# Three small product-and-remainder steps moved from GpSimd to VectorE, with one operand in PSUM

**Profiler page.** The page is one execution under the profiler, slowest core; times in us unless marked ns, Lnnn a source line. Parts: engine busy times, 40 slices in busy tenths (PEclk is TensorE's granted clock), DMA queues, the critical chain, the costliest instruction groups (busy, mean ns, idle before and its releaser), DMA issues.

```text
span 291.1 us, 3044 instructions; the slowest of 8 cores (283.9 to 291.1 us)
## 1 busy us (share of the span) xinstructions
PE 262.4 (90%) x932; PEld 173.7 (60%) x932; DVE 228.4 (78%) x160; ACT 208.5 (72%) x229; POOL 250.9 (86%) x90
## 2 busy tenths in 40 slices
PE   0096499999989999999999997999999999999895
PEld 0042137476565858585858584766767676767574
DVE  0261399997599798799997699989797799994761
ACT  3062389696796969497969497888877798878613
POOL 5787019999999999999999999999999999989800
PEclk9998759999999999999999999999999999999999
DMA  5799799939439981899977908999849279600000
GB/s 136 151 235 213 182 206 224 202 78 229 98 71 216 243 176 45 164 238 229 244 160 134 224 19 135 221 257 244 196 91 222 50 112 213 160 0 2 0 0 0
DMA packets 22289, 43.80 MB, mean 150 GB/s; under 512 B 13665, under 2 KB 14322, under 8 KB 18434
## 3 DMA queue, kind: packets, MB, share of 16 engines
q1 hardware_dynamic: 20034, 41.00, 64.6%
q10 hardware_dynamic: 1216, 1.56, 2.2%
q0 software_dynamic: 1024, 1.05, 2.0%
HBM read 40.19 MB, written 2.10 MB: 145 GB/s over the span
## 4 chain that ended last, share of the span: by engine, by line
PE 29%; issue 27%; POOL 26%; DVE 8%; ACT 4%; another core or an unknown queue 3%; DMA 2%; ACTq 0%; DVEq 0%; POOLq 0%
POOL zl L310 21%; PE y L848 9%; PE y L785 7%; PE y L854 6%; PE y L826 3%; POOL rows L301 3%; ACT zh L507 2%; DMA z<-in_w 2%; DVE z L688 2%; PE y L834 2%; DVE zl L694 2%; DVE z L632 1%; POOL zql L338 1%; POOL zq L328 1%
## 5 line engine op out<-in xcount | busy, mean ns | idle before, releaser
L310 POOL TENSOR_TENSOR zl<-z,zh 128x2048 fp32r<-128x2048 f32 x46 | 210.3, 4597 | 14.3 <-ACT zh L507 14.1
L688 DVE TENSOR_TENSOR z<-topA,xrot 128x2048 f32<-128x2048 f32 x48 | 109.4, 2278 | 0.3 <-POOL zl L310 0.3
L507 ACT ACTIVATE zh<-z 128x2048 fp32r<-128x2048 f32 x48 | 90.1, 1907 | 4.1 <-DVE z L688 4.1
L490 ACT ACTIVATE topA<-y,cols 32x512 f32<-32x512 f32 (+1 forms) x96 | 62.3, 649 | 23.0 <-PE y L804 13.2
L848 PE MATMUL y<-zh,w1h 128*128 128x512 f32 x192 | 75.3, 392 | 0.0
L848 PE MATMUL y<-zh,w1l 128*128 128x512 f32 x192 | 74.8, 389 | 0.0
L785 PE MATMUL y<-z,w 128*128 128x512 f32 x128 | 62.9, 635 | 6.8 <-DVE z L632 4.4
L854 PE MATMUL y<-zl,w1h 128*128 128x512 f32 x192 | 58.4, 426 | 4.3 <-POOL zl L310 3.9
L854 PEld LDWEIGHTS y<-zl,w1h 128*128 128x128 f32 x192 | 35.4, 188 | 20.6 <-POOL zl L310 7.1
L785 PEld LDWEIGHTS y<-z,w 128*128 128x128 f32 x128 | 25.4, 202 | 34.3 <-issue 27.6
L848 PEld LDWEIGHTS y<-zh,w1h 128*128 128x128 f32 x192 | 36.2, 189 | 8.1 <-issue 0.5
(11 more groups left out here) (62 smaller groups left out, 161.3 us busy)
## 6 DMA issues: line engine op xcount, KB each, us to landing
xrot<-x_rows SPq DMA_DIRECT2D x120, 256.0 KB, 6.5
xoth<-x_rows SPq DMA_DIRECT2D x56, 64.0 KB
x_rows<-rows SPq DMA_DIRECT2D x31, 64.0 KB, 6.1
zps<-zqh SPq DMA_DIRECT2D x12, 64.0 KB, 2.0
z<-in_w ACTq DMA_DIRECT2D x1, 640.0 KB, 5.7
rows<-in_table,table_rows POOLq DMA_INDIRECT x32, 5.7
z<-in_w SPq DMA_DIRECT2D x1, 512.0 KB
xlow<-x_rows SPq DMA_DIRECT2D x8, 64.0 KB, 4.7
```

Of the source, the lines that this page charges most:

```text
L310: nc.gpsimd.tensor_tensor(zl[:, i, :, :], z[:, i, :, :], zh[:, i, :, :].bitcast(F32), ALU.subtract).then_inc(z_low[i], 1)
L490: nc.scalar.activation(left[dst:dst + n, i, :], l0_out(t)[DIRECT + h:DIRECT + h + n, :], ACT.Relu, bias=bias0[DIRECT + h:DIRECT + h + n, : ...
L507: nc.scalar.activation(zh[:, i, :, :], z[:, i, :, :], ACT.Copy).then_inc(z_high[i], 1)
L688: nc.vector.tensor_tensor(z[:, i, :, :], hidden, x, ALU.mult).then_inc(z_made[i], 1)
```

**Starting point.**

| | before |
|---|---|
| median of 3 runs (lowest to highest) | 294.6 us (294.56 to 307.96) |
| span of the profiled execution, slowest core (all cores) | 291.1 us (283.9 to 291.1) |
| TensorE (PE) busy | 262.4 us, 90% |
| GpSimd (POOL) busy | 250.9 us, 86% |
| VectorE (DVE) busy | 228.4 us, 78% |
| ScalarE (ACT) busy | 208.5 us, 72% |
| product `zq` on POOL, 3 of them | 1.27 us each |
| remainder `zql` on POOL, 3 of them | 1.31 us each |
| gather on POOL, 32 of them | 0.99 us each |
| transfer to `zps`, from issue to landing | 2.0 us |
| granted TensorE clock, slowest core, mean | 0.977 of full speed |

**Computes.**

```python
z = jnp.einsum('bhd,bfd->bhfd', hidden, x).reshape(B, hidden.shape[1] * F, D)
y = jnp.einsum('bcd,oc->bod', z, w) + b[None, :, None]
y = jax.nn.relu(y)
if i != n_layers - 1:
    hidden, direct = (y[:, :size // 2, :], y[:, size // 2:, :])
else:
    direct = y
...
return jnp.concatenate(finals, axis=1).sum(-1)
```

**Patch.** The product and the remainder of each set are now done by VectorE. ScalarE first copies the set's left operand into a PSUM tile (`set_left`); the product `zq` is in PSUM too. Both lie in the two 512-column blocks of the tile `zc`, which holds layer 1's short product, so ScalarE's copy waits until the short remainder of this tile is made, and the next short product waits for the set's remainder. The product is made at the end of the tile's VectorE stream, the remainder in the next tile, behind layer 0's products. ScalarE's rounding moves from ahead of the short rounding to behind the tile's third rounding. On SyncE the transfers to the stack are issued behind the tile's loads and no longer ahead of them.

```diff
-        zq = sb("zq", [P, N])
+        set_left = topA[:, LEFTS, :]
+        zq = topA[:, LEFTS + 1, :]
@@ GpSimd
-            def products_set(k):
-                ...
-                nc.gpsimd.tensor_tensor(zq[mine, :], xlow[mine, :], xhigh[mine, :], ALU.mult).then_inc(set_made, 1)
-            def low_set(k):
-                ...
-                nc.gpsimd.tensor_tensor(zql[mine, :], zq[mine, :], zqh[mine, :].bitcast(F32),
-                                        ALU.subtract).then_inc(set_low, 1)
-                if t in SET_AT:
-                    products_set(SET_AT.index(t))
                 low1(0, t)
                 for n in late[0:1]:
                     gather(n)
-                if t in SET_AT:
-                    low_set(SET_AT.index(t))
@@ SyncE
-                n = t // PAIR_TILES + 1
-                if t % PAIR_TILES == 0 and ALONE <= PAIR_TILES * n < TILES:
-                    stack_pair(n)
                 if t + X_SLOTS < TILES:
...
                     load_x(sp, u, [1])
+                n = t // PAIR_TILES + 1
+                if t % PAIR_TILES == 0 and ALONE <= PAIR_TILES * n < TILES:
+                    stack_pair(n)
@@ ScalarE
+            def place_set(k):
+
+                act.wait_ge(set_in, 32 * set_pairs_before(k + 1))
+                act.wait_ge(short_low, SET_AT[k] + 1)
+                mine = slice(0, PAIR_ROWS * len(SETS[k]))
+                nc.scalar.activation(set_left[mine, :], xlow[mine, :], ACT.Copy).then_inc(set_placed, 1)
...
-                if t in SET_AT:
-                    round_set(SET_AT.index(t))
                 round_short(t)
...
                 round1(1, t)
+                if t in SET_AT:
+                    place_set(SET_AT.index(t))
                 round1(2, t)
+                if t in SET_AT:
+                    round_set(SET_AT.index(t))
@@ VectorE
                 at_least(dve, short_low, t)
+                at_least(dve, set_low, sum(a < t for a in SET_AT))
                 nc.vector.tensor_tensor(zc, hidden, x, ALU.mult).then_inc(short_made, 1)
...
+            def products_set(k):
+
+                dve.wait_ge(set_placed, k + 1)
+                mine = slice(0, PAIR_ROWS * len(SETS[k]))
+                nc.vector.tensor_tensor(zq[mine, :], set_left[mine, :], xhigh[mine, :], ALU.mult).then_inc(set_made, 1)
+
+            def low_set(k):
+
+                dve.wait_ge(set_high, k + 1)
...
+                nc.vector.tensor_tensor(zql[mine, :], zq[mine, :], zqh[mine, :].bitcast(F32),
+                                        ALU.subtract).then_inc(set_low, 1)
...
                 if t and t + 1 < TILES:
                     products0(t + 1)
+                if t - 1 in SET_AT:
+                    low_set(SET_AT.index(t - 1))
...
                 products1(2, t)
+                if t in SET_AT:
+                    products_set(SET_AT.index(t))
```

More of the change, by code:

```diff
@@ L192, in build @@
         set_in = sem("set_in")
+        set_placed = sem("set_placed")
         set_made = sem("set_made")
@@ L688, in products1 @@
                 nc.vector.tensor_tensor(z[:, i, :, :], hidden, x, ALU.mult).then_inc(z_made[i], 1)
+            def products_set(k):
[4 more added lines that the diff above has]
+                dve.wait_ge(set_high, k + 1)
+                if k:
+                    for s in range(STACK_SLOTS):
+                        used = [n for n in range(SETS[0][0], SETS[k][0]) if n % STACK_SLOTS == s]
+                        dve.wait_ge(stack_in[s], len(used) * STACK_LOADS)
+                mine = slice(0, PAIR_ROWS * len(SETS[k]))
+                nc.vector.tensor_tensor(zql[mine, :], zq[mine, :], zqh[mine, :].bitcast(F32),
+                                        ALU.subtract).then_inc(set_low, 1)
             def low1(i, t):
```

**Estimate beforehand.** TensorE was taken to set the pace, waiting for GpSimd in two sets' tiles: 294.6 - 2.36 - 1.95 = 290.3 us, taken as 290.8 us for some wait returning at the ScalarE-VectorE exchange; range 288.8 to 294.4 us.

**After the run.** Change in run time: +4.2%.

| | before | after |
|---|---|---|
| median (lowest to highest), 4 runs each | 301.28 us (294.56 to 316.44) | 307.11 us (305.15 to 308.13) |
| ratio after to before, disturbed runs left out | | 1.042 (95% interval 1.035 to 1.048) |
| time of the profiled execution | not kept | 307.49 us |
| its span, slowest core (all cores) | 291.1 us (283.9 to 291.1) | 305.7 us (296.0 to 305.7) |
| GpSimd busy, slowest core | 250.9 us | 244.2 us |

Some runs of any of these kernels are slower, with a lower clock on the cores of one die where the cores were listed, and comparisons leave them out: two of the four of before here (307.96 and 316.44 us), three of the seven of before beside the experiments (307.03 to 316.22 us) and one with the order alone (317.33 us).

What follows compares the result with a forecast made beforehand.

Steps and rivals of the forecast that it cites:

- What bounds the kernel: Almost everywhere TensorE sets the pace at 14.93 us a tile; GpSimd runs just under that at 14.8 us.
- What the move takes away: TensorE's waits for GpSimd's `zl` in the tiles of the first two sets, 2.36 and 1.95 us; nothing in the third.
- the first term: Tile of the first set: TensorE needs 17.29 us, 2.36 us over its pace, spent waiting for GpSimd's `zl`.
- What the move adds: In each set 0.63 us of ScalarE and twice 0.6 us of VectorE, covered by idle time of both engines.
- The strongest case for a slower kernel: Copy, product and rounding enter the loop of all three sets, 1.9 us each: 300.3 us; chance of over 2% slower 0.04.
- The step that failed: On SyncE the stack lands behind the loads but, issued some 9 us before TensorE reads it, still comes in time.

**Why the prediction was wrong.**

The forecast was 290.8 us (288.8 to 294.4), against 294.6 us before; measured were 307.1 us, with a ratio of 1.042 (1.035 to 1.048) to before.

**The main cause.** The change has two parts, and the smaller one in the diff decides: on SyncE the three small transfers of a stack (64 KB each; the stack `zps` is what layer 0's last matmul reads) are now issued behind the tile's eight x loads (256 KB each). On the slowest core they land up to 11.8 us after their issue, where the median was 2.0 us, and TensorE, which is ready for the first stack 3.7 us after its last issue, stands still for 13.2 us in two holes. With this order alone, and the products still on GpSimd, the kernel took 305.4 to 308.4 us in three runs; with the move to VectorE alone, and the old order, it took 290.39 us. The kernel before took 294.85 us beside them.

**What bounds the kernel: right.** TensorE sets the pace with 14.93 us a tile. In the changed kernel eight of the sixteen tiles, 6 to 13, keep exactly this pace.

**What the move takes away: right in kind, the first term too large.** The forecast was 2.36 us in the tile of the first set and 1.95 us in that of the second, from GpSimd's lag, and nothing in the third. The second set's tile went from 16.9 to 14.9 us on every core, 2.0 us, and the third's stayed at 14.9 us. The first set's tile, measured from one tile's first `zp` matmul (layer 1's, behind layer 0 in each tile) to the next one's, went from 16.4 to 15.0 us on the one core where no transfer was late (core 3), 1.4 us. With the move alone it went from 17.8 to 16.3 us in the mean of the eight cores, 1.5 us, and on core 4 it didn't get shorter (18.1 and 19.4 us). The two tiles give 3.5 us, where 4.3 us had been summed up. The whole kernel with the move alone took 290.39 us, 4.5 us under the median of before beside it (3.6 to 5.0 us, by the runs taken); that the total came so near the forecast 290.8 us is in part luck. With the new order alone, the products still on GpSimd, the second set's tile took 15.9 us, so behind the holes half of the 2.0 us is there without the move.

**What the move adds: right.** It was priced at two VectorE operations of 0.6 us and a copy of 0.63 us on ScalarE in each set, in idle time. VectorE's took 0.70 and 0.68 us and ScalarE's 0.58 us, and with the move alone the kernel got faster. The strongest case for a slower kernel, 300.3 us through this exchange, did not come about: the kernel got slower by another path.

**The step that failed.** The prediction said that the stack lands behind the loads but is issued some 9 us before TensorE reads it, and so still comes in time. It put the cost of the new place at nothing, without a sum for the landing. The 9 us was the margin of the kernel before: 8.6 us from the first of its three issues to the read on the slowest core, 7.4 us from the last. In the changed kernel 87.50 - 83.83 = 3.7 us are left from the last issue to TensorE's readiness. But the landing decides: with the new order alone, and the products still on GpSimd, the margin was 8.0 us on the slowest core and the stack was 3.8 us late; with the old order and the products on VectorE, a margin of 86.89 - 83.39 = 3.5 us was enough.

The profile's 2.0 us to landing was the time of a transfer with nothing ahead of it, and no price for the new place. The old order kept the way clear: SyncE stood at the wait for the set's remainder (on the slowest core of before it issued nothing from 69.9 to 81.8 us), and this held back the loads of one tile. On that core the DMA engines had run nearly empty (0.12 busy from 76 to 80 us); on the others they were still full with the loads of one tile, and the stack came within the 7.4 to 8.3 us that it had. In the new order SyncE puts the loads in at 70.6 to 74.9 us and 78.8 to 82.5 us, the stack after them, and the DMA engines are at 0.99 to 1.15 of full until it has landed. Now the loads of two tiles are ahead of the stack. Those of one are 8 x 256 KB, 2.1 MB, and at the 209 to 291 GB/s of these windows that is 7 to 10 us of full DMA engines, by estimate. This could have been summed up from the page of before: 2.1 MB at its highest rate, 257 GB/s, are 8 us, which with the 2.0 us of a free transfer is more than the 9 us, before anything that is already under way.

**What came on top.** A hole costs more than its wait. The granted clock went from 2.4 to 1.2 GHz while TensorE stood, and four matmuls behind the hole took 3.62 us and not 1.88 us. The tiles behind the two holes took 17.0 and 17.1 us, 4.3 us over the pace of 14.93 us together. The account on core 4 (the fastest core of before and the slowest of after), before against after, closes so: + 18.9 us in tiles 2 to 5, - 2.0 us in the second set's tile, + 3.4 us before tile 2 (the start differs from execution to execution by as much between cores), + 1.6 us in what follows the last tile's first `zp` matmul: 21.9 us, and the spans, 283.9 and 305.7 us, are 21.8 us apart. The slowest cores of the two executions differ by 14.6 us. The move's gain in tile 2 is lost in the hole, since TensorE then waits for a transfer and no longer for GpSimd: with the late transfers, the move brings nothing that can be told from the runs' spread.

**What stays open.** With the stack issued by ScalarE, into its own queue, the kernel took 301.99 us. The hole before the first stack stayed (6.1 to 7.0 us on six cores), so full DMA engines delay a small transfer in an otherwise empty queue too: 7.3 us to landing on the slowest core. The hole before the second stack went, but there ScalarE issued the stack as the loads began and not behind them. How much of the 11.8 us is the queue's and how much the engines' these runs don't divide, because this kernel changed the time of the issue against the loads as well.

**What to carry to other kernels.**

A small transfer that an engine waits for goes ahead of the bulk loads, even if its producer then holds them back: price its landing by the bytes issued before it over the measured rate, not by its landing time in a trace where nothing was ahead of it, and compare that with the time until it is read. Here another engine's queue took away only 5.1 us of the loss, since the loads fill the same DMA engines. When a diff has two parts, sum them apart; here the move was worth about 4 us and the order alone cost 306.4 - 294.85 = 11.6 us, and the gain in the expected place could be seen in a kernel that was slower on the whole.

**What was not expected of the hardware.**

Transfers of 64 KB in a queue of their own took up to 7.3 us on the slowest core, and up to 8.6 us on another, while another queue's loads kept the DMA engines at full; with nothing ahead of them they took 1.9 to 2.0 us. Behind sixteen loads of 256 KB in one queue they took up to 13.6 us, in the kernel with the old order and the products on VectorE, where TensorE read them 20 us after their issue and lost nothing. The granted clock was 0.55 of full in the stretch of 90 to 93 us, after TensorE stopped at 87.5 us, and still at half from 98 to 100 us, with TensorE at work again since 95.7 us; from 100 to 102 us it was 0.87.
